# The output bias of a recurrent block: an addition on GpSimd in place of a matmul on TensorE

## The chip, the cores and the metric

The kernel runs on one core of one Trainium2 chip. The metric is the device time of one execution in microseconds (us), taken as the median of several runs. The engines of a core are TensorE (PE in the profile, with its weight loads as PEld), VectorE (DVE), ScalarE (ACT), GpSimd (POOL) and SyncE (SP); the last issues DMA transfers. Each has its own queue of instructions, and they wait for each other with semaphores.

## What is computed

The input x has 16 batches of 512 rows of 128 numbers. Each row is normalised to xn. From xn come two results, which are joined at the end:

```python
xn = _layernorm(x, axis=-1)
# recurrent branch: s
z = layernorm(xn) * gamma + beta
g, v = split(z @ in_w + in_b)
v = causal_dwconv(v, dw_w, dw_b) + scan(v, sigmoid(log_decay)) @ mix_w + mix_b
s = xn + (sigmoid(g) * v) @ out_w + out_b
# mixture of 8 experts, the best two for each row: g
g = silu(ffn(xn))
out = x + s * g
```

The `out_b` at the end of `s` is what this case is about: a vector of 128 numbers that is added to each row of s.

## The kernel before, in words

A start phase (to about 97 us) loads all of x, normalises it, and keeps xn in SBUF in the tensor `xn`, 64 tiles of 128 rows, four to a batch; a record of a tile has 128 numbers and five more for the routing. TensorE computes the router's logits, VectorE picks two experts for each row, and GpSimd scatters the records to an array in DRAM that is sorted by expert (`scatter`, L571, one indirect DMA for each of 128 tiles and choices). Not all rows are sorted at once: the batches go in four stages of 3, 4, 5 and 4.

The main phase runs over 142 tiles of sorted rows (`experts_schedule`, L307, eight tiles to an iteration). SyncE loads a tile, TensorE turns it (L1525), ScalarE and VectorE split it into a high and a low half (L805, L1299), TensorE makes the gate and up products with three matmuls of 512 columns each (L1389 to L1391, in the helper `three`), ScalarE applies silu (L838), VectorE multiplies the two (L1363, the hidden product), TensorE turns that (L1556) and multiplies it down (L1566), ScalarE weighs the result (L814), and GpSimd scatters it to the rows' places in DRAM (`scatter_y`, L600, L606), four tiles (a quad) at a time.

Beside eight tiles of the experts runs one batch of the recurrent branch. It is cut into 32 pieces, and each engine has a function `mixer_piece` that says beside which tile a piece stands; the order is written out by hand. For VectorE these are the taps of the convolution (L1218, six for each of two halves, both inputs in SBUF), the scans (L1225), the addition of the mixing product (L1232), the gate (L1243) and, last, `s_out` (L1252). For TensorE the last piece of a batch is `out_product` (L1485): a matmul of bias rows into the bank MC (L1493), and onto it the projection, 16 matmuls (L1497). The bias rows carry out_b in two halves of reduced precision, whose sum is out_b to full precision, and `first_two` picks these two rows. VectorE builds both in the start phase (`mixer_constants`, L1125, from L1133 on). `s_out` adds the bank to the batch's xn in place (L1256); from then on that part of `xn` holds s. It waits for the product and for the batch's scatters to be confirmed (`confirm_batch`, L596), since they read the same records. When it is done, the bank is free for the turning of a later batch's z (`z_turn`, L1440).

GpSimd's order in the main phase is the loop over the 36 quads at L633: first a share of the scatters that the next stage is due (none are left from quad 20 on), then the four result scatters of the quad, each when its tile is weighed. From quad 27 on there are also, after a quad's scatters, the additions of the final stage: `add_x` (L618, L622) and `sum_pairs` (L612, L615) for the batches of the first part. A ring of 16 result tiles lies between ScalarE and GpSimd's scatters.

Of the kernel before, what the change touches and what calls it, by code (L numbers as in the profile page):

```python
# [5 lines left out]
def recurrent_moe_block(nc, x, gamma, beta, in_w, in_b, dw_w, dw_b, log_decay, mix_w, mix_b,  # L6
# [4 lines left out]
    P = 128  # L11
    B, T, D = x.shape
# [69 lines left out]
    with ctx:  # L82
# [16 lines left out]
        bias_rows = sb("bias_rows", [P, S, D], F32R)  # L99
        first_two = sb("first_two", [P, P], F32R)  # L100
# [44 lines left out]
        outb_raw, outb_pick = acc[:, 2 * T + CB * D:2 * T + CB * D + D], chl[:, 1, 0, 0:D]  # L145
# [125 lines left out]
        s_bias = sem("bias_rows_steps")  # L271
# [33 lines left out]
        BIAS_STEPS = 5  # L305
# [62 lines left out]
        def _(sp):  # L368
# [24 lines left out]
            for dst, src in ((route_w[:, :], w_route),  # L393
# [8 lines left out]
                             (outb_raw, out_b.rearrange("(a d) -> a d", a=1)  # L402
# [108 lines left out]
        def _(pool):  # L511
# [87 lines left out]

            def scatter_y(q):  # L600
                if q >= 2:
                    pool.wait_ge(s_ys[q % 2], 16 * QT * (q // 2))
                    pool.sem_inc(s_ysb, 1)
                for t in range(q * QT, min(q * QT + QT, TILES)):
                    pool.wait_ge(s_fye, t + 1)
                    pool.indirect_dma_start(  # L606
                        y_tok[0 if t < PT0[1] else 1],
                        bass.IndirectOffsetOnAxis(ap=to_row[:, t:t + 1], axis=0),
                        y_ring[:, t % RING * D:(t % RING + 1) * D], None
                        ).then_inc(s_ys[q % 2], 16)  # L610
# [22 lines left out]
            for q in range(QUADS):  # L633
                s = next((s for s in range(1, NSTAGES) if done < B0[s + 1] * S * TOPK), None)
                if s is not None:
# [3 lines left out]
                    for n in range(min(burst, left)):  # L639
                        scatter(done)  # L640
                        done += 1
                scatter_y(q)
# [213 lines left out]
        def _(dve):  # L856
# [268 lines left out]
            def mixer_constants():  # L1125
# [7 lines left out]
                bias = Linked(dve, s_bias)  # L1133
                dve.wait_ge(s_const, 2)
                bias(V.tensor_tensor(out=outb_pick, in0=ident[:, 0:1].to_broadcast([P, D]),
                                     in1=ident[:, 1:2].to_broadcast([P, D]), op=ALU.add),
                     wait=False)
                bias(V.tensor_copy(bias_rows[:, 0, :], outb_raw))
                bias(V.tensor_scalar(out=bias_rows[:, 1, :], in0=bias_rows[:, 0, :].bitcast(F32),
                                     scalar1=ident[:, 0:1], scalar2=None, op0=ALU.mult),  # L1140
                     wait=False)
                bias(V.tensor_tensor(out=outb_raw, in0=outb_raw,
                                     in1=bias_rows[:, 0, :].bitcast(F32), op=ALU.subtract))
                bias(V.scalar_tensor_tensor(out=bias_rows[:, 2, :], in0=outb_raw,
                                            scalar=ident[:, 1:2],
                                            in1=bias_rows[:, 1, :].bitcast(F32),
                                            op0=ALU.mult, op1=ALU.add))
                assert bias.n == BIAS_STEPS
                V.tensor_copy(first_two[:, :], outb_pick.bitcast(F32))
                for j in (0, 1, 3):  # L1150
                    last = V.tensor_copy(bias_rows[:, j, :], bias_rows[:, 2, :].bitcast(F32))
                last.then_inc(s_bias, 1)
# [99 lines left out]
            def s_out(b):  # L1252
                dve.wait_ge(s_o, b + 1)
                dve.wait_ge(s_scb, b + 1)
# [130 lines left out]
        def _(pe):  # L1385
# [31 lines left out]
            def count(r):  # L1417
# [5 lines left out]
                if r == len(ROUTES) - 1:  # L1423
                    pe.wait_ge(s_bias, BIAS_STEPS + 1)
# [60 lines left out]
            def out_product(b):  # L1485
# [5 lines left out]
                if not past(b):  # L1491
                    pe.wait_ge(s_bias, BIAS_STEPS + 1)
                mm(banks[MC][:, :], first_two[:, :],  # L1493
                   bias_rows[:, :, :].rearrange("p j d -> p (j d)"), start=True, stop=False)
                for j in range(S):
                    for c in range(CB):
                        last = mm(banks[MC][:, j * D:(j + 1) * D],  # L1497
                                  gated[:, c, j * P:(j + 1) * P], outw[:, c, :],
                                  start=False, stop=(j == S - 1 and c == CB - 1))
# [108 lines left out]
```

## Time and profile before

| what | value |
|---|---|
| median of 3 runs | 678.39 us (678.34 to 680.41) |
| the profiled execution: its own time | 678.04 us |
| its span in the profile | 676.2 us |
| mean granted TensorE clock | 0.979 of full speed |
| GpSimd's indirect DMAs of results (L606) | 142, 1172 ns each |
| GpSimd waiting for ScalarE's weighed result (L814) before them | 152.9 us in all |
| taps on VectorE (L1218) | 192, 775 ns each on average |

How to read the profile: it holds one execution, all times in us from the start of the span unless marked ns. Busy time counts an engine's instructions, not its waits. The chain of waits is followed back from the last instruction: at each step to what released it, or to the instruction before it on its engine; each piece of it has a start and a length, and the lengths add up to the span. In rows in order of time, brackets give the idle time of the engine before an instruction and what ended it. Matmuls overlap in TensorE's pipeline, and their ends are modelled.

### The profile page before, as it was taken

How to read it: one execution, taken by the hardware profiler on the slowest of the kernel's cores; microseconds unless marked ns; L12 is line 12 of the kernel's file. 1: busy time of each engine (PE TensorE's matmuls, PEld its weight loads, DVE VectorE, ACT ScalarE, POOL GpSimd, SP SyncE). 2: the span in 40 equal slices, each digit the busy share in tenths (PEclk: the TensorE clock that was granted, in tenths of full speed). 3: DMA queues.
4: the chain of work that ended last, by engine and by line, in shares of the span. 5: the costliest groups of instructions: out<-in, count | busy, mean ns of one | idle time of the engine just before them, and what ended most of it. 6: DMA issues, size and time to landing. Idle time of an engine off the chain costs nothing.

```text
span 676.2 us, 14731 instructions
## 1 busy us (share of the span) xinstructions
PE 586.6 (87%) x3624; PEld 513.5 (76%) x3625; DVE 500.2 (74%) x1116; ACT 405.1 (60%) x901; POOL 378.5 (56%) x342
## 2 busy tenths in 40 slices
PE   2555638979899999999999999999999999999950
PEld 2555627858788888888888889888888878787940
DVE  6855667777877778687877778786877788987523
ACT  3565637636566666675757666665757566564631
POOL 3257671767766667776545557532323344757643
PEclk9999999979999999999999999999999999999985
DMA  8934521122212211221111111211111422546453
GB/s 202 276 113 145 100 72 39 59 64 66 68 49 61 57 52 53 76 63 56 52 42 49 48 48 56 59 36 28 40 32 41 158 64 68 175 147 196 134 188 116
DMA packets 68392, 58.25 MB, mean 86 GB/s; under 512 B 10272, under 2 KB 59552, under 8 KB 68352
## 3 DMA queue, kind: packets, MB, share of 16 engines
q1 hardware_dynamic: 59200, 38.64, 21.2%
q0 software_dynamic: 9152, 19.13, 8.6%
q8 instruction: 19, 0.31, 0.2%
q14 instruction: 21, 0.17, 0.1%
HBM read 33.48 MB, written 24.26 MB: 85 GB/s over the span
## 4 chain that ended last, share of the span: by engine, by line
PE 74%; DVE 14%; issue 4%; ACT 3%; SPq 1%; POOL 1%; DMA 1%; POOLq 0%; DVEq 0%; ACTq 0%
PE bank L1566 16%; PE bank L1389 13%; PE bank L1391 13%; PE bank L1390 12%; PE bank L1556 8%; PE bank L1497 4%; DVE acc_gates L1218 2%; PE bank L1406 2%; PE bank L1525 2%; PE bank L1398 2%; DVE work L1363 1%; DVE vpad L1225 1%; ACT xn L666 1%; PE bank L1447 1%; POOL y L622 1%
## 5 line engine op out<-in xcount | busy, mean ns | idle before, releaser
L606 POOL DMA_INDIRECT y_tok<-work,to_row x142 | 166.5, 1172 | 177.1 <-ACT work L814 152.9
L577 POOL DMA_INDIRECT sorted_x<-xn,rows x128 | 138.5, 1082 | 42.5 <-issue 41.3
L1566 PE MATMUL bank<-dn_w,hid_t 128*128 x1136 | 150.4, 275 | 1.1 <-ACT work L814 1.0
L1218 DVE SCALAR_TENSOR_TENSOR acc_gates<-vpad,params,acc_gates 128x512 f32<-128x512 f32 (+1 forms) x192 | 148.8, 775 | 1.2
L1566 PEld LDWEIGHTS bank<-dn_w,hid_t 128*128 128x128 f32 x1136 | 138.1, 192 | 1.8 <-issue 1.8
L1389 PE MATMUL bank<-gu_w,xhl 128*128 x284 | 126.4, 445 | 10.2 <-DVE work L1363 7.7
L845 ACT ACTIVATE hid_t<-bank 128x512 f32<-128x512 f32 x142 | 84.6, 596 | 71.9 <-PE bank L1556 71.5
L1363 DVE TENSOR_TENSOR work<-work,bank 128x512 f32<-128x512 f32 x142 | 97.3, 685 | 27.9 <-PE bank L1391 16.5
L1391 PE MATMUL bank<-gu_w,xhl 128*128 x284 | 112.7, 397 | 0.0
L1390 PE MATMUL bank<-gu_w,xhl 128*128 x284 | 112.2, 395 | 0.0
L1299 DVE TENSOR_TENSOR xhl<-bank,xhl 128x128 fp32r<-128x128 f32 x142 | 40.7, 287 | 84.7 <-ACT xhl L805 84.4
L805 ACT ACTIVATE xhl<-bank 128x128 fp32r<-128x128 f32 x142 | 38.8, 273 | 88.4 <-PE bank L1525 88.4
L838 ACT ACTIVATE work<-bank 128x512 f32<-128x512 f32 x142 | 84.6, 596 | 11.9 <-PE bank L1391 6.7
L1556 PE MATMUL bank<-ident,work 128*128 128x128 f32 x568 | 85.5, 273 | 0.0
L1556 PEld LDWEIGHTS bank<-ident,work 128*128 128x128 f32 x568 | 70.4, 141 | 17.0 <-issue 0.4
L1389 PEld LDWEIGHTS bank<-gu_w,xhl 128*128 128x128 f32 x284 | 54.0, 190 | 26.1 <-issue 17.4
L1391 PEld LDWEIGHTS bank<-gu_w,xhl 128*128 128x128 f32 x284 | 53.9, 190 | 12.3
L1390 PEld LDWEIGHTS bank<-gu_w,xhl 128*128 128x128 f32 x284 | 54.5, 192 | 5.7
L814 ACT ACTIVATE work<-bank,w_slot 128x128 f32 (+1 forms) x142 | 51.9, 366 | 5.0 <-PE bank L1566 2.8
L1525 PE MATMUL bank<-ident,work 128*128 128x128 f32 x142 | 39.3, 277 | 12.0 <-DMA work<-sorted_x 9.3
L1225 DVE TENSOR_TENSOR_SCAN vpad<-params,vpad 128x512 f32<-128x512 f32 x32 | 38.9, 1216 | 0.0
L765 ACT ACTIVATE chl<-vpad 128x512 fp32r<-128x512 f32 x32 | 20.1, 627 | 22.4 <-DVE vpad L1225 22.4
(174 smaller groups left out, 896.9 us busy)
## 6 DMA issues: line engine op xcount, KB each, us to landing
work<-sorted_x SPq DMA_DIRECT2D x142, 66.5 KB, 1.9
y<-y_tok SPq DMA_DIRECT2D x12, 512.0 KB, 5.9
xn<-in_L_attn_x_dram SPq DMA_DIRECT2D x8, 512.0 KB, 7.2
y<-in_L_attn_x_dram SPq DMA_DIRECT2D x16, 256.0 KB, 3.2
out_dram<-y SPq DMA_DIRECT2D x16, 256.0 KB, 2.2
y_tok<-work,to_row POOLq DMA_INDIRECT x142
work<-in_L_ffn_Wg_dram SPq DMA_DIRECT2D x8, 256.0 KB, 4.3
work<-in_L_ffn_Wu_dram SPq DMA_DIRECT2D x8, 256.0 KB, 4.4
```

The source lines that it names most:

```text
L577: pool.indirect_dma_start(sorted_x[part_of(b)], bass.IndirectOffsetOnAxis(ap=rows[:, k, t:t + 1], axis=0), records[:, t, :], None).then_in ...
L606: pool.indirect_dma_start(y_tok[0 if t < PT0[1] else 1], bass.IndirectOffsetOnAxis(ap=to_row[:, t:t + 1], axis=0), y_ring[:, t % RING * D: ...
L838: act.activation(silu_h[:, k % 2, :], banks[GP][:, :], ACT.Silu).then_inc(s_fs, 1)
L845: act.activation(hid_t[:, (k - 1) % 2, :], banks[HT][:, :], ACT.Copy).then_inc(s_fht, 1)
L1218: V.scalar_tensor_tensor(out=a, in0=vpad[:, c, k:k + T], scalar=dww_c[:, c * K + k:c * K + k + 1], in1=a, op0=ALU.mult, op1=ALU.add).then_ ...
L1363: V.tensor_tensor(out=h, in0=h, in1=banks[UP][:, :], op=ALU.mult).then_inc(s_fh, 1)
L1389: mm(out_ps, stat[0], mov[0], start=start, stop=False)
L1390: mm(out_ps, stat[0], mov[1], start=False, stop=False)
L1391: return mm(out_ps, stat[1], mov[0], start=False, stop=stop)
L1525: nc.tensor.transpose(banks[XT][:, 0:P], x_slots[:, k, 0:D], ident[:, :]).then_inc(s_fx, 1)
L1556: last = nc.tensor.transpose(banks[HT][:, n * P:(n + 1) * P], silu_h[:, par, n * P:(n + 1) * P], ident[:, :])
L1566: last = mm(banks[YP][:, 0:D], hid_t[:, par, n * P:(n + 1) * P], dn_w[:, bass.ds(w + n * D, D)], start=(n == 0), stop=(n == HB - 1))
```

## The change

`out_b` is kept in SBUF as a tile of 128 equal rows, `out_bias`. For each batch, GpSimd adds it to the batch's part of `xn` (`add_out_bias`, one instruction for four tiles of 128 x 128), in the loop over quads: in every second quad, q = 1, 3, ... 31 for batches 0 to 15, after that quad's share of scatters and ahead of its result scatters. It waits until the batch's scatters are confirmed and until ScalarE has read the batch's xn for the recurrent branch (`s_z`). `s_out` then waits for that addition in place of the confirmed scatters. The bias matmul, the two tensors that it needed and VectorE's steps that built them are gone; the projection's first matmul for each tile now starts its own part of the bank. TensorE's last count of the start waits for the constants' third step in place of the bias steps.

```diff
--- before.py
+++ after.py
@@ -96,8 +96,7 @@
         gated = sb("gated", [P, CB, T])
         blank_tiles = gated[:, :, :].rearrange("p c t -> p (c t)")[:, 0:BLANKS * REC] \
             .rearrange("p (j c) -> p j c", c=REC)
-        bias_rows = sb("bias_rows", [P, S, D], F32R)
-        first_two = sb("first_two", [P, P], F32R)
+        out_bias = sb("out_bias", [P, D])
         ident = sb("ident", [P, P])
         route_w = sb("route_w", [P, E])
         rows = sb("rows", [P, TOPK, NS], U32)
@@ -142,7 +141,6 @@
         z = sb("z", [P, T])
         inw_raw, mixw_raw = gates[:, 0:2 * H], gates[:, 2 * H:2 * H + CB * H]
         outw_raw = acc[:, 2 * T:2 * T + CB * D]
-        outb_raw, outb_pick = acc[:, 2 * T + CB * D:2 * T + CB * D + D], chl[:, 1, 0, 0:D]
         xn_t = [vpad[:, 0, 0:T], vpad[:, 1, 0:T]]
         tri_r = sb("tri_r", [P, 2, P], F32R)
         tri, ones_r = tri_r[:, 0, :], tri_r[:, 1, :]
@@ -268,7 +266,7 @@
         s_yl = sem("state_lo")
         s_mx = sem("mix_product")
         s_gv = sem("gated_sum")
-        s_bias = sem("bias_rows_steps")
+        s_bias = sem("out_bias_added")
         s_o = sem("out_product")
         s_s = sem("s_ready")
 
@@ -302,7 +300,6 @@
                 self.engine.wait_ge(self.counter, self.n)
 
         WEIGHT_STEPS = 6
-        BIAS_STEPS = 5
 
         def experts_schedule(fori, step):
 
@@ -399,7 +396,7 @@
                              (dwb_c, dw_b.rearrange("(c p) -> p c", p=P)),
                              (mixb_c, mix_b.rearrange("(c p) -> p c", p=P)),
                              (ld_c, log_decay.rearrange("(c p) -> p c", p=P)),
-                             (outb_raw, out_b.rearrange("(a d) -> a d", a=1)
+                             (out_bias[:, :], out_b.rearrange("(a d) -> a d", a=1)
                               .to_broadcast([P, D]))):
                 with nc.allow_non_contiguous_dma(reason="a few small parameters"):
                     sp.dma_start(dst, src).then_inc(s_params, 16)
@@ -597,6 +594,16 @@
                 pool.wait_ge(s_sc[b % 2], 16 * TOPK * S * (b // 2 + 1))
                 pool.sem_inc(s_scb, 1)
 
+            def add_out_bias(b):
+
+                pool.wait_ge(s_scb, b + 1)
+                pool.wait_ge(s_z, S * (b + 1))
+                v = x_of(b)
+                nc.gpsimd.tensor_tensor(out=v, in0=v, in1=out_bias[:, :]
+                                        .rearrange("p (j d) -> p j d", j=1)
+                                        .to_broadcast([P, S, D]), op=ALU.add
+                                        ).then_inc(s_bias, 1)
+
             def scatter_y(q):
                 if q >= 2:
                     pool.wait_ge(s_ys[q % 2], 16 * QT * (q // 2))
@@ -639,6 +646,8 @@
                     for n in range(min(burst, left)):
                         scatter(done)
                         done += 1
+                if q % 2 == 1 and q // 2 < B:
+                    add_out_bias(q // 2)
                 scatter_y(q)
                 b = 2 * (q - FIN_QUAD)
                 if 0 <= b - 2 < FIN_IN:
@@ -1130,26 +1139,6 @@
                 step(V.tensor_tensor(out=addb_c, in0=dwb_c, in1=mixb_c, op=ALU.add))
                 step(V.tensor_scalar(out=bias_c[:, 0:CB], in0=bias_c[:, 0:CB], scalar1=0.5,
                                      scalar2=None, op0=ALU.mult))
-                bias = Linked(dve, s_bias)
-                dve.wait_ge(s_const, 2)
-                bias(V.tensor_tensor(out=outb_pick, in0=ident[:, 0:1].to_broadcast([P, D]),
-                                     in1=ident[:, 1:2].to_broadcast([P, D]), op=ALU.add),
-                     wait=False)
-                bias(V.tensor_copy(bias_rows[:, 0, :], outb_raw))
-                bias(V.tensor_scalar(out=bias_rows[:, 1, :], in0=bias_rows[:, 0, :].bitcast(F32),
-                                     scalar1=ident[:, 0:1], scalar2=None, op0=ALU.mult),
-                     wait=False)
-                bias(V.tensor_tensor(out=outb_raw, in0=outb_raw,
-                                     in1=bias_rows[:, 0, :].bitcast(F32), op=ALU.subtract))
-                bias(V.scalar_tensor_tensor(out=bias_rows[:, 2, :], in0=outb_raw,
-                                            scalar=ident[:, 1:2],
-                                            in1=bias_rows[:, 1, :].bitcast(F32),
-                                            op0=ALU.mult, op1=ALU.add))
-                assert bias.n == BIAS_STEPS
-                V.tensor_copy(first_two[:, :], outb_pick.bitcast(F32))
-                for j in (0, 1, 3):
-                    last = V.tensor_copy(bias_rows[:, j, :], bias_rows[:, 2, :].bitcast(F32))
-                last.then_inc(s_bias, 1)
 
             def mixer_ready():
                 dve.wait_ge(s_lg, B)
@@ -1251,7 +1240,7 @@
 
             def s_out(b):
                 dve.wait_ge(s_o, b + 1)
-                dve.wait_ge(s_scb, b + 1)
+                dve.wait_ge(s_bias, b + 1)
                 v = x_of(b)
                 V.tensor_tensor(out=v, in0=v, in1=by_row(banks[MC][:, :]), op=ALU.add
                                 ).then_inc(s_s, 1)
@@ -1421,7 +1410,7 @@
                 if r:
                     pe.wait_ge(s_place, r)
                 if r == len(ROUTES) - 1:
-                    pe.wait_ge(s_bias, BIAS_STEPS + 1)
+                    pe.wait_ge(s_prep, 3)
                 mm(counts(r)[0], ones_r, picked[:, 0:gw], start=True, stop=True)
                 mm(counts(r)[1], tri, picked[:, 0:gw], start=True, stop=True).then_inc(s_cnt, 1)
 
@@ -1488,15 +1477,11 @@
                     pe.wait_ge(s_zl, b + 2)
                 else:
                     pe.wait_ge(s_s, b)
-                if not past(b):
-                    pe.wait_ge(s_bias, BIAS_STEPS + 1)
-                mm(banks[MC][:, :], first_two[:, :],
-                   bias_rows[:, :, :].rearrange("p j d -> p (j d)"), start=True, stop=False)
                 for j in range(S):
                     for c in range(CB):
                         last = mm(banks[MC][:, j * D:(j + 1) * D],
                                   gated[:, c, j * P:(j + 1) * P], outw[:, c, :],
-                                  start=False, stop=(j == S - 1 and c == CB - 1))
+                                  start=(c == 0), stop=(c == CB - 1))
                 last.then_inc(s_o, 1)
 
             def mixer_piece(b, n):
```

## Rows read from the trace of the kernel before

**Rows 1.** The page's part 1: busy us, share, instructions.

```profile
PE 586.6 (87%) x3624; PEld 513.5 (76%) x3625; DVE 500.2 (74%) x1116; ACT 405.1 (60%) x901; POOL 378.5 (56%) x342
```

**Rows 2.** Busy us by stretch (start:end, length), then granted clock, DMA.

```profile
169.00:181.00 12.00, 9.65 (x62) 7.80 (x60) 11.23 (x36) 7.95 (x19) 9.26 (x10) 1.00 0.22 66
181.00:544.00 363.00, 363.00 (x2334) 319.82 (x2335) 281.28 (x543) 236.24 (x530) 199.02 (x170) 1.00 0.19 55
...
563.00:583.00 20.00, 19.26 (x124) 15.99 (x122) 18.28 (x33) 13.27 (x30) 12.27 (x9) 1.00 0.44 132
```

**Rows 3.** The chain of waits, 283 to 316 us: start, step, what.

```profile
285.08 0.23 PE bank L1493
285.31 1.78 PE bank L1497 x16
...
294.26 0.23 PE bank L1389
...
315.73 0.23 PE bank L1493
```

**Rows 4.** VectorE in order of time, 70 to 100 us (start, us, what).

```profile
77.54 0.29 DVE L1135 TENSOR_TENSOR chl<-ident 128x128 fp32r<-128x128 f32 x1
...
79.05 0.49 DVE L1151 CAST bias_rows<-bias_rows 128x128 fp32r<-128x128 f32 x3
...
83.92 2.36 DVE L947 TENSOR_TENSOR gu_w<-work,gu_w 128x1024 fp32r<-128x1024 f32 x2 [4.37 <-ACT gu_w L678]
```

**Rows 5.** Instructions of line 622: ns min/median/max, first and last start.

```profile
L622 POOL TENSOR_TENSOR y<-y x12: 1261/1282/1336, 563.5 to 643.7; 128x512 f32<-128x512 f32 x12
```

**Rows 6.** GpSimd in order of time, 140 to 300 us.

```profile
145.51 1.45 POOL L606 DMA_INDIRECT y_tok<-work,to_row  x1 [2.12 <-DMA sorted_x<-xn,rows]
...
168.75 1.04 POOL L577 DMA_INDIRECT sorted_x<-xn,rows  x1 [0.31 <-issue]
...
274.36 0.96 POOL L606 DMA_INDIRECT y_tok<-work,to_row  x1 [0.30 <-issue]
```

**Rows 7.** VectorE in order of time, in the long stretch.

```profile
290.68 0.66 DVE L1256 TENSOR_TENSOR xn<-xn,bank 128x512 f32 x1
...
292.23 0.69 DVE L1363 TENSOR_TENSOR work<-work,bank 128x512 f32<-128x512 f32 x1
...
532.73 0.29 DVE L1299 TENSOR_TENSOR xhl<-bank,xhl 128x128 fp32r<-128x128 f32 x1 [2.26 <-ACT xhl L805]
```

**Rows 8.** GpSimd in order of time, 540 to 676 us.

```profile
544.15 2.53 POOL L615 TENSOR_TENSOR y<-y 128x512 f32<-128x512 f32 x2
...
570.56 3.43 POOL L615 TENSOR_TENSOR y<-y 128x512 f32<-128x512 f32 x2
...
574.14 1.25 POOL L606 DMA_INDIRECT y_tok<-work,to_row  x1 [0.16 <-issue]
```

**Rows 9.** VectorE in order of time, 541 to 620 us.

```profile
544.69 2.55 DVE L1248 TENSOR_TENSOR chl<-vpad,chl 128x512 fp32r<-128x512 f32 x1
...
569.37 1.78 DVE L1218 SCALAR_TENSOR_TENSOR acc_gates<-vpad,params,acc_gates 128x512 f32<-128x512 f32 x1
...
571.08 0.67 DVE L1363 TENSOR_TENSOR work<-work,bank 128x512 f32<-128x512 f32 x1
...
572.98 1.56 DVE L1218 SCALAR_TENSOR_TENSOR acc_gates<-vpad,params,acc_gates 128x512 f32<-128x512 f32 x1
...
575.05 1.52 DVE L1218 SCALAR_TENSOR_TENSOR acc_gates<-vpad,params,acc_gates 128x512 f32<-128x512 f32 x2
...
581.26 1.14 DVE L1319 SCALAR_TENSOR_TENSOR weighed<-mask,work 128x8 f32<-128x8 f32 x1
...
613.26 1.40 DVE L1312 TENSOR_TENSOR mask<-work,tile_code 128x8 f32<-128x8 f32 x1
```

**Rows 10.** VectorE in order of time, 140 to 200 us.

```profile
148.98 0.69 DVE L1232 TENSOR_TENSOR acc_gates<-acc_gates,bank 128x512 f32<-128x512 f32 x1 [1.80 <-PE bank L1391]
...
171.53 1.54 DVE L1218 SCALAR_TENSOR_TENSOR acc_gates<-vpad,params,acc_gates 128x512 f32<-128x512 f32 x2
```

## The prediction

> **What bounds the kernel now.** I read the shares of the engines first. TensorE is busy 87% of the span, VectorE 74%, GpSimd 56% [rows 1]: TensorE is the first suspect, but an average hides the stages. The busy time by stretch settles where the suspicion holds. From 181 to 544 us TensorE is busy for all of the 363 us: each of its instructions that goes there shortens the run by its own step. From 169 to 181 us and from 563 to 583 us it is not full, and VectorE is nearly full instead (11.23 of 12 us, 18.28 of 20 us) [rows 2]; a stretch like the latter comes once more, from 597 to 617 us. So there are three short places where a VectorE delay is paid in full, and one long one where TensorE time is.
>
> The chain of waits says what the bias product costs there. Its matmul is 0.23 us of the chain, ahead of 16 projection matmuls of 1.78 us [rows 3]. (The duration that the profile gives for one matmul is longer, as matmuls overlap in a pipeline; the chain's step is what the next instruction waits for, and the step is what I use.)
>
> **The change, part by part.**
>
> *Removed from TensorE:* one matmul for each of 16 batches, 16 x 0.23 = 3.7 us. It stands on the chain in the long stretch; in the VectorE-bound places the chain still goes through the projection before VectorE takes over, so a projection that ends 0.23 us sooner also starts VectorE's part sooner. I take all of it: **-3.7 us**. Its weight load went beside other matmuls: 0.
>
> *Removed from VectorE's start:* the bias steps, from 77.54 to 79.5 us. Behind them VectorE stands idle for 4.37 us until ScalarE has written the next expert's weights [rows 4]. That wait becomes 6.4 us long; 0. If ScalarE were no longer late, at most the 2.0 us would come back. The late count's wait on the bias constants moves to a counter that was complete before them, and out_b's load only changes its destination: 0 for both.
>
> *Added to GpSimd:* 16 additions of 128x512. The nearest rows are its additions at the end, 1.26 to 1.34 us each, 1.28 in the middle [rows 5]; both operands in SBUF and the same shape, so 16 x 1.28 = 20 us of GpSimd time. GpSimd has the time (44% of the span is idle). What is queued behind each addition is the next four row scatters and the next batches' scatters. Are those late for somebody? VectorE's final s addition for a batch comes long after: in the tightest place, batch 4's, GpSimd reaches the spot at 274.36 us [rows 6], and VectorE wants the result at 290.68 us [rows 7], 16 us later. Where scatters to the next stage are due, the addition stands behind them in its quad. The scatters of results have a ring of four quads. Price of the new waits: 0; it would be up to 1.3 us for a stage whose tiles are loaded late.
>
> *The price that is not in GpSimd's own time* is what its addition does to VectorE. Here the rows of the end are plain, because GpSimd adds there already:
> - Two GpSimd additions run from 544.15 for 2.53 us [rows 8]. A VectorE subtraction with both inputs in SBUF, begun at 544.69, takes 2.55 us [rows 9]: it ends only after both.
> - The tap at 569.37 takes 1.78 us, the one at 572.98 takes 1.56; two unhindered taps together take 1.52. So they lose 1.0 and 0.8 us. The product at 571.08, of which one input is in PSUM, takes 0.67 as always [rows 9].
> - It goes both ways: two GpSimd additions at 570.56 between those taps take 3.43 us, not 2.53 [rows 8].
>
> So an addition holds up VectorE instructions with two SBUF inputs, by at most its own 1.28 us, and they hold it up. I price the 16 by where they land.
>
> - *Batch 0* (at 145.51 [rows 6]): VectorE then waits 1.80 us for TensorE before 148.98 [rows 10]. 0.
> - *Batch 1.* GpSimd ends the quad's scatters at 168.75 + 1.04 = 169.8 us [rows 6], and is by then late by batch 0's addition and by what VectorE holds that up, 1.3 to 1.8 us: it adds from some 171.3 to 172.6. At 171.53 VectorE has two taps in a row [rows 10], in the stretch where it is full. Bounds 0 and 1.28 us; the tap rows lost 0.8 and 1.0 with fewer such instructions next to them, so **+1.2**.
> - *Batches 2 to 9.* VectorE is delayed by 0.5 to 1.28 us, but TensorE works through it if VectorE is ahead by more. The tightest spot: VectorE's hidden product from 292.23, over at 292.9 [rows 7], frees the bank for TensorE's up product, on the chain at 294.26 [rows 3]: 1.3 us of room, or 1.1 with the handover. Most delays fit; batches 5 to 9 may stick out by about 0.1 us. Bounds 0 and 8 x 1.28 = 10 us; near the lower: **+0.4**.
> - *Batches 10 to 13.* No scatters stand in front any more, so GpSimd adds straight after the quad before, where VectorE has two taps and then waits 2.26 us (before 532.73, the same once per batch) [rows 7]. 0.
> - *Batches 14 and 15* land right behind the pair of additions of the final stage, at 574.14 us [rows 8] and at the same place one batch later. The tap begun at 572.98 still runs to 574.54, so the addition goes from there to 575.8, and the tap due at 575.05 [rows 9] is held for 0.7 us, on the chain. Twice 0.7 is 1.5. But GpSimd's scatters then end later too, and the additions that today hold a VectorE instruction of eight columns (1.14 us at 581.26, 1.40 at 613.26 [rows 9], nearly all of it waiting) may begin after it: about one half of these stalls would go. Bounds -0.8 (both go) and +2.6 (neither goes, and two whole additions are lost); I take **+0.9**, 1.5 less a half of one stall.
>
> Sum: -3.7 + 1.2 + 0.4 + 0.9 = **-1.2 us**. Against the profiled execution that is 678.04 - 1.2 = 676.8 us (its span of 676.2 has 1.8 us around it). The median of the runs, 678.39, is 0.35 us above that execution, so I forecast 677.2 us.
>
> The price of a collision is also a matter for the notes. The Trainium skill ("SBUF — State Buffer", section "Who interferes with whom") calls the shared port an exclusive lock, held for the whole instruction, with the order of issue deciding who blocks. Taken at its worst, with GpSimd always first, the three places on the chain would cost 3 x 1.28 = 3.8 us, and the sum would be +0.5 us with batches 2 to 9 as above; going by the rows that lost 0.7 to 1.2 us it is -1.2. The trace agrees with the lock (2.55 us beside 2.53), and also shows partial losses, 0.8 and 1.0 us.
>
> **The rivals.**
>
> *A, the collisions cost nothing that lasts.* The additions fall between VectorE's two-input instructions, or the two stalls of the final stage go away both, and the delay of batch 1 is made up. For it: VectorE is idle 26% of the span, and the order among the two engines is a matter of tenths. Against it: VectorE is at 11.23 of 12 us where batch 1's falls [rows 2]. Time: 678.4 - 3.7 = 674.7 us.
>
> *B, slower: the delay reaches TensorE in the long stretch.* Place: batches 2 to 9, at the bank that the hidden product frees. It decides where VectorE comes over 1.1 us late: one whole addition, 1.28, is just over. If instructions queue behind one another (tap, scan, ScalarE's copy of the scan, its silu) so that 0.8 us of each of the eight is lost, that is 6.4 us in place of 0.4. With batch 1's 1.2 and the final stage's 1.5: -3.7 + 6.4 + 2.7 = +5.4, 683.8 us. Against it: GpSimd's last-stage additions today cost TensorE under 1 us in the 20 us from 563 [rows 2].
>
> *C, the change does nothing to the end.* The 0.23 us are the modelled end of a matmul, and the first projection matmul waits for its own weights just as long. For it: nothing but that ends on TensorE are modelled. Against it: a full TensorE with the step in the chain. Then 678.4 + 2.5 = 680.9 us with the same collisions, or 678.4 without.
>
> **How the numbers follow.** My forecast has 0.52, A 0.28, B 0.10, C 0.10. About 0.3%, 2.0 us, is what a measurement of this kernel can tell from no change: faster means under 676.35, slower above 680.4 us. The forecast's spread (batch 1 from 0 to 1.28, the final stage from -0.8 to +2.6) lies mostly inside, 0.05 of it below. A is below; B is above; C is split, 0.03 above. So faster 0.33, same 0.54, slower 0.13. A range for 8 in 10 must take in A's 674.7 and the upper bounds of the forecast, -3.7 + 1.3 + 1.0 + 2.6 = +1.2 (679.6), and a part of C: 674.4 to 680.3. The likeliest case by itself spans 675.5 to 679.0.
>
> **What would show it.** In the changed kernel the gaps between the chain's projections in the long stretch should shrink by 0.23 us per batch, from the 30.65 us between 285.08 and 315.73 [rows 3] to 30.42. GpSimd should show 16 additions of 1.26 to 1.8 us. Near 171 and 575 us and one batch after that, taps of over 1.2 us should stand beside them; in the long stretch such taps should be there too with TensorE still full. I am wrong if TensorE shows idle time between 181 and 544 us (B), if the taps near 171 us keep 0.76 us each (A), or if the gap per batch stays as it is (C).

## The result, and the profile after

The changed kernel takes 680.73 us in the median of 22 runs (678.75 to 683.57). The kernel before takes 678.37 us (22 runs, 677.23 to 680.69), run beside it on the same chip. The ratio is 1.0031, with an interval of 1.0018 to 1.0044: about 2.4 us slower, where 1.2 us less had been forecast. 680.73 is also above the upper end of the range, 680.3.

The page of the changed kernel (its profiled execution took 682.08 us), the shares of the engines and the granted clock in 40 slices:

```profile
span 680.3 us, 14722 instructions
...
PE 587.5 (86%) x3608; PEld 511.2 (75%) x3609; DVE 512.7 (75%) x1107; ACT 405.0 (60%) x901; POOL 394.2 (58%) x358
...
PEclk9999999989899999999999999999999999899985
```

Beside [rows 1], TensorE has 16 instructions fewer, VectorE 9 fewer and GpSimd 16 more. VectorE has fewer instructions and yet is busy 12.5 us longer: these are instructions that stand and wait for something. The shares themselves have hardly moved, so where the time went must be read by stretch, as in [rows 2]:

```profile
169.00:182.00 13.00, 9.89 (x59) 7.79 (x58) 12.32 (x37) 8.30 (x19) 10.37 (x11) 1.00 0.20 59
182.00:184.00 2.00, 2.00 (x8) 1.53 (x7) 1.49 (x4) 0.00 (x0) 1.42 (x2) 0.70 0.26 68
184.00:186.00 2.00, 2.00 (x10) 1.80 (x9) 1.24 (x2) 0.48 (x1) 1.67 (x2) 0.50 0.35 102
186.00:544.00 358.00, 357.51 (x2297) 313.06 (x2297) 288.09 (x537) 234.00 (x525) 206.80 (x180) 1.00 0.19 55
...
563.00:583.00 20.00, 19.71 (x132) 16.71 (x130) 18.47 (x32) 13.02 (x29) 12.62 (x9) 1.00 0.45 135
...
585.00:587.00 2.00, 1.47 (x4) 1.19 (x5) 2.00 (x6) 0.92 (x4) 0.26 (x1) 0.65 0.14 39
587.00:589.00 2.00, 2.00 (x6) 1.60 (x5) 2.00 (x2) 0.00 (x0) 2.00 (x2) 0.50 0.42 128
```

Two things are new. In the long stretch TensorE, which had been busy for all of it, stands still for 0.49 us by the profile. And the granted clock drops to 0.50, the lower of its two levels (1.2 GHz), in two places where the profile of before shows full clock: from about 182.8 and from about 585.6 us, for 3.4 us each, both right behind a wait of TensorE. These clock falls look like the obvious culprit; the experiments give them a small part only.

**The collisions.** GpSimd's additions of the changed kernel (L602) in order of time, for batches 1, 5, 9, 14 and 15, with one addition of the final stage (L629) among them:

```profile
171.83 1.19 POOL L602 TENSOR_TENSOR xn<-xn,out_bias 128x512 f32<-128x512 f32 x1
...
298.59 1.21 POOL L602 TENSOR_TENSOR xn<-xn,out_bias 128x512 f32<-128x512 f32 x1
...
426.25 1.20 POOL L602 TENSOR_TENSOR xn<-xn,out_bias 128x512 f32<-128x512 f32 x1
...
575.18 1.65 POOL L602 TENSOR_TENSOR xn<-xn,out_bias 128x512 f32<-128x512 f32 x1
...
583.39 1.29 POOL L629 TENSOR_TENSOR y<-y 128x512 f32<-128x512 f32 x1
...
610.36 1.65 POOL L602 TENSOR_TENSOR xn<-xn,out_bias 128x512 f32<-128x512 f32 x1
```

And VectorE's instructions next to them, in order of time (the taps are L1207 now, the steps with eight columns L1301 and L1308, the one with four L1317):

```profile
171.01 2.56 DVE L1207 SCALAR_TENSOR_TENSOR acc_gates<-vpad,params,acc_gates 128x512 f32<-128x512 f32 x2
...
298.71 1.65 DVE L1207 SCALAR_TENSOR_TENSOR acc_gates<-vpad,params,acc_gates 128x512 f32<-128x512 f32 x1
...
425.74 1.74 DVE L1308 SCALAR_TENSOR_TENSOR weighed<-mask,work 128x8 f32<-128x8 f32 x1
...
576.29 1.87 DVE L1207 SCALAR_TENSOR_TENSOR acc_gates<-vpad,params,acc_gates 128x512 f32<-128x512 f32 x2
...
582.85 1.87 DVE L1308 SCALAR_TENSOR_TENSOR weighed<-mask,work 128x8 f32<-128x8 f32 x1
...
617.24 0.16 DVE L1301 TENSOR_TENSOR mask<-work,tile_code 128x8 f32<-128x8 f32 x1
...
618.33 1.59 DVE L1317 TENSOR_TENSOR w_slot<-weighed 128x4 f32<-128x4 f32 x1
```

Two taps that take 1.54 us in [rows 10] take 2.56 beside the addition of batch 1. One tap beside batch 5's takes 1.65. A step of eight columns, 0.17 us when nothing is in its way, takes 1.74 beside batch 9's and ends at 427.48, with the addition (427.45). Beside batches 6 to 8 it is the step before that one, 1.42 us each; the one of batch 6:

```profile
320.15 1.42 DVE L1301 TENSOR_TENSOR mask<-work,tile_code 128x8 f32<-128x8 f32 x1
```

The Trainium skill ("SBUF — State Buffer", section "Who interferes with whom") has VectorE instructions with two SBUF inputs contend with GpSimd instructions that read SBUF, one fully blocking the other. The trace agrees: beside the additions of out_b the losses run from 0.34 us (576.29, two taps) to 1.57 us (425.74).

**How a held tap comes to stop TensorE.** ScalarE of the changed kernel in order of time, behind the tap at 298.71, then TensorE with its waits in brackets:

```profile
303.32 0.63 ACT L774 ACTIVATE chl<-vpad 128x512 fp32r<-128x512 f32 x1 [1.55 <-DVE vpad L1214]
303.86 0.58 ACT L847 ACTIVATE work<-bank 128x512 f32<-128x512 f32 x1
```

```profile
181.50 0.49 PE L1378 MATMUL bank<-gu_w,xhl 128*128 x1 [1.78 <-DVE work L1352]
...
304.71 0.49 PE L1378 MATMUL bank<-gu_w,xhl 128*128 x1 [0.19 <-issue]
...
428.30 0.50 PE L1378 MATMUL bank<-gu_w,xhl 128*128 x1 [0.30 <-DVE work L1352]
...
585.53 0.76 PE L1378 MATMUL bank<-gu_w,xhl 128*128 x1 [1.23 <-DVE work L1352]
```

The tap is followed on VectorE, four instructions on, by the scan (L1214). ScalarE copies the scan's result (L774) and does the silu (L847) only behind that copy. While the copy waits 1.55 us (0.94 in the kernel without additions), the silu, whose input is ready, stands behind it, and TensorE's next gate product needs the bank that the silu reads. The profile puts the 0.19 us before that product down to "issue"; that it is the silu follows from the times, as it ends at 304.44 and the product starts at 304.71. This is the queue that rival B had named: tap, scan, ScalarE's copy, its silu.

### The profile page after: what moved, and what is told of

Read it like the earlier page. It is cut to its first block, busy times and chain, and to the rows that moved or that the text cites. A ratio compares the mean times of both kernels' runs of the same rounds, so it can differ in the third digit from the quotient of the medians.

```text
span 680.3 us, 14722 instructions
## 1 busy us (share of the span) xinstructions
PE 587.5 (86%) x3608; PEld 511.2 (75%) x3609; DVE 512.7 (75%) x1107; ACT 405.0 (60%) x901; POOL 394.2 (58%) x358
## 4 chain that ended last, share of the span: by engine, by line
PE 73%; DVE 14%; issue 5%; ACT 3%; SPq 1%; DMA 1%; POOL 1%; POOLq 0%; DVEq 0%; ACTq 0%
PE bank L1551 16%; PE bank L1378 13%; PE bank L1380 12%; PE bank L1379 12%; PE bank L1541 8%; PE bank L1482 4%; DVE acc_gates L1207 3%; PE bank L1395 2%; PE bank L1510 2%; PE bank L1387 2%; DVE work L1352 1%; DVE vpad L1214 1%; ACT xn L675 1%; PE bank L1436 1%; DMA acc_gates<-in_L_attn_out_w_dram 1%
## 5 line engine op out<-in xcount | busy, mean ns | idle before, releaser
L574 POOL DMA_INDIRECT sorted_x<-xn,rows x128 | 135.6, 1059 | 42.4 <-issue 42.1
L1207 DVE SCALAR_TENSOR_TENSOR acc_gates<-vpad,params,acc_gates 128x512 f32<-128x512 f32 (+1 forms) x192 | 159.0, 828 | 1.2
L847 ACT ACTIVATE work<-bank 128x512 f32<-128x512 f32 x142 | 84.6, 596 | 11.7 <-PE bank L1380 6.3
L1510 PE MATMUL bank<-ident,work 128*128 128x128 f32 x142 | 39.2, 276 | 12.9 <-DMA work<-sorted_x 9.4
L1214 DVE TENSOR_TENSOR_SCAN vpad<-params,vpad 128x512 f32<-128x512 f32 x32 | 38.9, 1216 | 0.0
L774 ACT ACTIVATE chl<-vpad 128x512 fp32r<-128x512 f32 x32 | 20.0, 626 | 23.7 <-DVE vpad L1214 23.7
```

What stands on the lines that cost most here:

```text
L574: pool.indirect_dma_start(sorted_x[part_of(b)], bass.IndirectOffsetOnAxis(ap=rows[:, k, t:t + 1], axis=0), records[:, t, :], None).then_in ...
L847: act.activation(silu_h[:, k % 2, :], banks[GP][:, :], ACT.Silu).then_inc(s_fs, 1)
L1207: V.scalar_tensor_tensor(out=a, in0=vpad[:, c, k:k + T], scalar=dww_c[:, c * K + k:c * K + k + 1], in1=a, op0=ALU.mult, op1=ALU.add).then_ ...
L1510: nc.tensor.transpose(banks[XT][:, 0:P], x_slots[:, k, 0:D], ident[:, :]).then_inc(s_fx, 1)
```

## The experiments

Below, "drift" is a time difference in us between two profiled executions at the start of VectorE's hidden product of the same tile. All drifts are taken against the kernel without additions (no_add, the first experiment). One row for every eight tiles; "at" is the time of that tile in no_add:

```
tile  at     before after after_third kept_matmul writes_only move_three best_places best_fill_more
  7  126.4   -1.95  -1.57   -1.72       -1.80       0.06       -1.92      -1.66       -1.92
 15  163.8   -1.01  -1.53   -0.63       -0.63       0.10       -1.92      -1.64       -3.46
 23  197.5   -0.75   1.12    1.04        2.95       0.12       -1.93      -1.62       -3.48
 47  289.0   -0.17   1.15    1.18        3.68       0.29       -1.84      -1.62       -3.47
 55  319.5    0.02   2.81    2.84        5.32       0.34       -0.14      -1.62       -3.47
 79  410.9    0.61   2.11    2.16        4.88       0.50       -0.77      -1.62       -3.48
 87  441.3    0.80   2.78    2.83        5.76       0.55       -0.14      -1.62       -3.47
111  532.5    1.39   2.78    2.83        6.35       0.71       -0.14      -1.59       -3.45
119  564.7    1.49   2.74    2.79        6.47       0.67        0.41      -1.01       -2.95
127  597.2    1.76   5.40    3.89        7.81       0.73        1.13      -1.01       -2.98
135  628.0    2.00   5.96    4.45        8.61       0.77        1.11      -1.00       -2.96
```

A column that stays level pays nothing there. The first row holds a clock fall that only no_add and writes_only have (105.7 to 109.2 us, ahead of tile 7), so all others begin 1.6 to 2.0 us ahead. The kernel before and after_third have a fall of the same length in the same place (some 6.8 us from 143 to 150 us) and no other up to 650 us, so their two columns compare without the clock.

**1. No additions (no_add): the matmul's price by itself.** GpSimd only counts up, and s is without out_b.

```diff
-                nc.gpsimd.tensor_tensor(out=v, in0=v, in1=out_bias[:, :]
...
-                                        ).then_inc(s_bias, 1)
+                pool.sem_inc(s_bias, 1)
```

> The changed kernel with GpSimd's 16 additions left out (out_b is not added at all; GpSimd only signals), so it shows the removed matmul alone. Theory 1 (the removal brings its 3.7 us; three additions, of batches 1, 14 and 15, lengthen stretches in which VectorE is the bound, and the longer stalls of TensorE then bring its clock down): 674.7 us, 3.7 under the kernel before, and no stretch at the lower clock near 184 or 587 us. Theory 2 (the removal brings nothing, the additions cost 2.3 us): 678.4 us. Theory 3 (the removal brings 3.7 us, but all additions of the long stretch cost TensorE a little): 674.7 us as well.

Measured: 675.98 us, 0.9958 (0.9943 to 0.9973) of before, 1.3 us above the expected 674.7. The projections on its chain of waits:

```profile
285.48 1.79 PE bank L1478 x16
...
315.93 1.79 PE bank L1478 x16
```

They are 30.45 us apart, against 30.65 in [rows 3]. So a matmul of bias rows costs 0.20 us per batch, 0.19 to 0.20 in every batch of the drift from tile 23 to 111, and the additions give back more than all of it: 680.73 - 675.98 = 4.8 us.

**2. Additions and a matmul (kept_matmul).** The matmul back in its place, with a product that the projection overwrites:

```diff
+                mm(banks[MC][:, :], mixw[:, 0, 0, 0:P], gu_w[:, 0:T], start=True, stop=True)
                 for j in range(S):
```

> The changed kernel with its additions, and with a matmul of 512 columns put back in the old place (its result is overwritten by the projection). Theory 1: the additions at their full price, 680.7 + 3.7 = 684.4 us. Theory 2: 680.7 us, as the matmul costs nothing. Theory 3: 684.4 us.

Measured: 684.58 us, 1.0087 (1.0071 to 1.0104); the two theories that gave 684.4 hold. Matmul and additions add up, 3.9 us above the changed kernel; additions that slow VectorE do not hide the matmul. How near it came to 684.4 is in part luck: from tile 23 to 111 this matmul costs about 0.15 us per batch, and the column has a clock fall (1.66 us, between tiles 20 and 21) that after_third has not.

**3. Three additions moved (move_three).** Batch 1's one quad later, those of 14 and 15 to the end of the scatters of the quad before:

```diff
-                if q % 2 == 1 and q // 2 < B:
+                if q % 2 == 1 and q // 2 < B and q // 2 != 1 and q // 2 < 14:
                     add_out_bias(q // 2)
+                if q == 4:
+                    add_out_bias(1)
                 scatter_y(q)
+                if q in (28, 30):
+                    add_out_bias(q // 2)
```

> The changed kernel with three of its 16 additions elsewhere in GpSimd's order: batch 1's one quad later (ahead of the result scatters of quad 4), those of batches 14 and 15 ahead of the final stage's additions of quads 28 and 30 and not behind them. Theory 1: all but some tenths of the removal's gain is left, 675.2 us, between 674.5 and 676.2, no VectorE tap held near 171, 576 and 611 us, no lower clock there. Theory 2: 680.7 us less what the three collisions cost without the clock, about 679. Theory 3 (the other 13 additions carry the loss): 679.5 us or above.

Measured: 677.85 us, 1.0005 (0.9991 to 1.0019): 2.9 us back, but above the 674.5 to 676.2 of theory 1. Its column shows why. Batch 1's addition is free at its new place (-1.92, -1.93). Those of 14 and 15 lose 0.54 and 0.72 us at theirs (tiles 111 to 127). And the step of 1.70 at batches 5 and 6 (tiles 47 to 55) is still there, with a net 1.79 us lost over batches 2 to 9 (tiles 23 to 111). So the long stretch is not nearly free.

**4. A write in place of the addition (writes_only).** GpSimd waits for the same and is busy 0.85 us (an addition takes 1.19), but reads nothing from SBUF, and s is without out_b:

```diff
+        unread = sb("unread", [P, 880])
...
-                nc.gpsimd.tensor_tensor(out=v, in0=v, in1=out_bias[:, :]
...
-                                        ).then_inc(s_bias, 1)
+                if b:
+                    pool.wait_ge(s_bias, b)
+                nc.gpsimd.memset(unread[:, :], 0.0).then_inc(s_bias, 1)
```

> The changed kernel with each of GpSimd's 16 additions replaced by a fill of 128x880 with zeros into a tile that nobody reads (about 0.9 us of GpSimd, writing SBUF and reading none; out_b is not added). If the additions cost by holding the SBUF inputs of VectorE (theory 1), this is as fast as without additions, 676.0 us, and its taps near 171 us keep 0.76 us. If they cost by making GpSimd late (theory 4: the scatters behind them, or the final stage's additions), it stays above 679 us.

Measured: 676.48 us, 0.9975 (0.9962 to 0.9988). GpSimd's writes of batches 1 and 2, and then VectorE's taps beside them:

```profile
172.18 0.85 POOL L604 MEMSET unread<- 128x880 f32 x1
...
200.29 0.87 POOL L604 MEMSET unread<- 128x880 f32 x1
```

```profile
172.65 1.54 DVE L1206 SCALAR_TENSOR_TENSOR acc_gates<-vpad,params,acc_gates 128x512 f32<-128x512 f32 x2
...
200.40 0.74 DVE L1206 SCALAR_TENSOR_TENSOR acc_gates<-vpad,params,acc_gates 128x512 f32<-128x512 f32 x1
```

The first write runs to 173.03, over the start of the taps, and the two taps keep their 1.54 us; the second lies over a whole tap, which keeps its 0.74. The drift grows by 0.05 us per batch, without steps. GpSimd's own time and the lateness of the scatters behind it are therefore worth at most that; the price of the addition comes with its reading. On this the Trainium skill ("SBUF — State Buffer", section "Who interferes with whom": "not with one that only writes it") agrees with the run.

**5. All additions at free places (best_places).** The same 16 additions, most of them moved to where VectorE, behind the instructions that are held, would wait anyway:

```diff
+            ADD_AHEAD, ADD_BEHIND = {1: 0, 4: 1}, {4: (2,), 6: (3,), 8: (4, 5), 12: (6,), 14: (7,), 16: (8,), 18: (9,), 20: (10,), 22: (11,), 24: (12,), 26: (13, 14), 28: (15,)}
...
-                if q % 2 == 1 and q // 2 < B:
-                    add_out_bias(q // 2)
+                if q in ADD_AHEAD:
+                    add_out_bias(ADD_AHEAD[q])
                 scatter_y(q)
+                for b in ADD_BEHIND.get(q, ()):
+                    add_out_bias(b)
```

> The changed kernel with its additions moved in GpSimd's order to the place where VectorE has two taps and then waits 2.26 us, right behind the result scatters of an even quad (batch 0 stays, batch 1 ahead of quad 4; batches 2, 3 behind quads 4, 6; 4 and 5 behind 8; 6 to 9 behind 12 to 18; 10 to 12 behind 20 to 24 as before; 13 and 14 behind 26; 15 behind 28). Theory 1 with the places found in the runs so far: against the kernel before, -3.2 for the matmul, +0.5 for batch 15 and +0.3 for the pairs, so 676.0 us, between 675.2 and 677.2; no steps at batches 5 to 9. If the additions of the long stretch cost wherever they are, it is no better than with three of them moved, 677.9 us.

Measured: 676.71 us, 0.9975 (0.9959 to 0.9991), 4.0 us under the changed kernel. Its projections on the chain:

```profile
283.86 1.79 PE bank L1485 x16
...
314.31 1.79 PE bank L1485 x16
```

30.45 us, as without any additions. The column is level from tile 7 to 111; one loss is left, 0.58 us at tile 119. The new places are not free of collisions. GpSimd's addition of batch 2, and then VectorE's two taps beside it and its next instruction:

```profile
191.24 1.19 POOL L602 TENSOR_TENSOR xn<-xn,out_bias 128x512 f32<-128x512 f32 x1
```

```profile
191.19 2.59 DVE L1210 SCALAR_TENSOR_TENSOR acc_gates<-vpad,params,acc_gates 128x512 f32<-128x512 f32 x2
194.74 0.29 DVE L1291 TENSOR_TENSOR xhl<-bank,xhl 128x128 fp32r<-128x128 f32 x1 [0.96 <-ACT xhl L817]
```

The taps lose 1.05 us here too (2.59 against 1.54), but behind them VectorE still waits 0.96 us for ScalarE, so nothing is late. Same instructions, same number, another place: so it is the place that costs.

**6. The clock (fill_two, after_again, after_third, best_fill, best_fill_more).** TensorE gets matmuls that nobody reads ahead of the two waits behind which the clock fell (tiles 20 and 124), once and, to see how far executions differ, again (fill_two_again); the changed kernel itself is run twice more.

```diff
+                        if ends and half:
+                            for n in range({20: 8, 124: 6}.get(i, 0)):
+                                mm(banks[MC][:, 0:3 * P], xhl[:, k % 2, 0, :], gu_w[:, 0:3 * P],
+                                   start=True, stop=True)
```

> The changed kernel with matmuls that compute nothing of use in two of TensorE's stalls (8 of 384 columns in the middle of the fifth tile step beside batch 1, 6 in that beside batch 14), into a bank that is free there. It adds work in the stall and takes nothing away, so by collisions alone it is no faster. If the fall of the clock after these stalls is a cost of its own (theory 1), the granted clock stays at the upper level near 184 and 587 us and the time falls by up to 3 us, to 678 us; if the lower clock was a chance of that one profiled execution, it stays at 680.7 us.

> The changed kernel with idle matmuls in two stalls, once more, beside the changed kernel itself in the same call. Both profiled executions of the changed kernel show two falls of the clock that the first profile with idle matmuls does not, 1.6 and 1.5 us each. If these falls are in every execution of the changed kernel, this is faster by some 3 us, 677.8 us. If they are in some executions only, or the clock falls elsewhere instead, it is faster by less than 1.5 us, 679.5 to 680.6 us.

> The changed kernel once more, for a second profile. If the lower clock near 184 and 587 us comes with the longer stalls in every execution, it is there again in both places and the profiled execution is near 682 us. If it is a matter of the execution, one or both are missing, and the profiled execution is nearer to the median of 680.7 us or under it.

> The changed kernel a third time, to stand beside the run before this one: 680.7 us, and for the theory that the falls of the clock vary between executions, a profile in which at least one of the two near 184 and 587 us is missing.

Measured: fill_two 680.40 us, 1.0022 (1.0011 to 1.0033), and 680.01, 1.0021 (1.0006 to 1.0037); the changed kernel 680.80, 1.0038 (1.0023 to 1.0053), and 680.90, 1.0052 (1.0036 to 1.0067). Full clock at both places in both profiles of fill_two, and a gain of only 0.3 us (against 680.73) and 0.9 us (against after_third): the expected 3 us are not there. The second profile of the changed kernel (after_again) has both falls again, but the third (after_third) shows why filling them brought so little, busy time by stretch around the two places:

```profile
176.00:188.00 12.00, 9.72 (x54) 7.50 (x53) 10.06 (x26) 6.00 (x15) 9.36 (x9) 1.00 0.21 63
583.00:592.00 9.00, 7.61 (x39) 5.93 (x40) 8.90 (x13) 4.59 (x11) 6.76 (x6) 1.00 0.36 105
```

(third column from the end: the granted clock.) Full clock there as well, without any filling: the falls differ between executions of the same program. Each run's mean granted clock, taken beside its time, sorts them. A fall of 3.4 us at half speed takes 3.4 / 2 / 680 = 0.0025 off that mean. Mean time of the runs in each group (their count):

```
mean granted clock  0.980 and over   0.977-0.979    0.976 and under   all
before               677.57 (41)     678.21 (18)     680.01 (22)     678.38
after (all three)    679.32  (7)     680.85 (26)     682.81 (13)     681.17
no_add               674.70  (5)     676.10  (3)     677.10  (4)     675.85
best_places          675.46  (5)     676.99  (4)     678.32  (3)     676.68
fill_two (both)      678.84  (7)     680.48 (17)        -            680.00
best_fill_more       673.40  (6)        -               -            673.40
```

At equal clock the changed kernel is slower by 1.75, 2.64 and 2.80 us; weighted by its own runs that is 2.55 of the 2.79 us between the means. The shift between the groups, which is the clock's part of the difference, is then about 0.2 us (0.6 if weighted by the runs of before, and 1.0 if only the runs of the highest clock are compared, of which the changed kernel has seven). The kernel before has falls too, at other places; in its own profile this one, busy time by stretch:

```profile
143.00:145.00 2.00, 0.26 (x1) 0.27 (x2) 1.78 (x8) 0.14 (x1) 0.39 (x1) 0.50 0.10 34
145.00:147.00 2.00, 2.00 (x5) 1.55 (x6) 1.64 (x4) 0.00 (x0) 1.45 (x1) 0.50 0.14 33
```

So the clock is worth something to any version, and 0.2 to 1.0 us of this comparison. On top of best_places, best_fill puts 20 such matmuls at tile 12, and best_fill_more 9 more at tile 20:

```diff
-                            for n in range({20: 8, 124: 6}.get(i, 0)):
+                            for n in range({12: 20, 20: 9}.get(i, 0)):
```

> The kernel of the run before this one, with 20 matmuls of 384 columns that compute nothing of use in the stall of TensorE from 140.5 to 144.7 us (the fifth tile step beside batch 0), behind which every profile so far shows the lower clock for 3.4 or 6.8 us. If the stall brings the clock down, it stays at the upper level there, and the time falls by 1.7 to 3.4 us against that run, to some 673.5 us. If the clock falls there for another reason, the time is the same or longer by some tenths.

> The additions at their better places, idle matmuls in the stall near 141 us, and 9 more in the stall near 180 us, where the profile with the first 20 showed the lower clock instead. If the fall there came from that stall, no lower clock is left between 103 and 650 us and the time is 1.5 us under that run, 673.1 us; if the clock falls at another place again, it stays at 674.6 us.

Measured: best_fill 674.62 us, 0.9944 (0.9923 to 0.9965), with the fall at 145 us gone but one at 178.3 us in its profile instead; best_fill_more 673.35 us, 0.9928 (0.9906 to 0.9949), six runs from 673.15 to 673.71. Its stretches:

```profile
143.00:151.00 8.00, 7.67 (x43) 6.41 (x42) 6.29 (x15) 2.21 (x7) 5.34 (x6) 1.00 0.27 72
176.00:188.00 12.00, 11.79 (x67) 9.95 (x67) 9.05 (x23) 6.41 (x18) 9.69 (x10) 1.00 0.22 67
583.00:592.00 9.00, 9.00 (x60) 7.88 (x59) 8.06 (x12) 5.66 (x12) 5.85 (x6) 1.00 0.73 228
```

Full clock from 97 to 650 us, and runs within 0.6 us of each other. This version beats both kernels: it keeps the change, at other places. The kernel before was not run with such matmuls, so how much of the gain they would bring there is not shown; without them the change at its better places is 1.1 us (by the medians) to 1.7 us (by the ratio) under the kernel before.

## Why the prediction was wrong

- **The matmul, -3.7: mis-sized.** 0.19 to 0.20 us per batch, 16 x 0.195 = 3.1 us. The step of 0.23 in the chain was not all won; the period fell from 30.65 to 30.45, not to 30.42. Rival C (nothing won) falls: at equal clock, no_add is 2.1 to 2.9 us under before.
- **VectorE's start, 0, and batch 0, 0: right** within some tenths. At tile 7 the changed kernel is 0.2 to 0.4 us later than before; why stays open. From tile 7 to 15 before drifts by 0.94 and after_third by 1.09: 0.15 us at most for batch 0.
- **GpSimd's lateness, 0: right.** At most 0.05 us per batch (writes_only), and nothing beside batches 10 to 13 with the additions themselves.
- **Batch 1, +1.2: the size near, in part by luck.** In the first profile it went as said: the two taps lost 1.0 us, and the drift from tile 15 to 23 is 1.0 once its clock fall (1.6 us) is taken off. In after_again and after_third GpSimd is some tenths earlier against VectorE, and its addition holds a scan of eight columns, 0.17 us by itself, while the taps keep their 1.54. From after_third, GpSimd, then VectorE:

```profile
171.46 1.21 POOL L602 TENSOR_TENSOR xn<-xn,out_bias 128x512 f32<-128x512 f32 x1
```

```profile
170.91 1.80 DVE L1076 TENSOR_TENSOR_SCAN y<-params,y 128x8 f32<-128x8 f32 x1
...
173.59 1.54 DVE L1207 SCALAR_TENSOR_TENSOR acc_gates<-vpad,params,acc_gates 128x512 f32<-128x512 f32 x2
```

The drift there is 1.67 us. The scan alone loses 1.63, so an addition holds an instruction by more than "at most its own 1.28 us", the bound that the text had drawn from taps.

- **Batches 2 to 9, +0.4: the step that failed.** The drift from tile 23 to 111 is 2.78 - 1.12 = 1.66 us in after, 1.79 in after_third. What failed is "the tightest spot": the room of 1.1 us was read correctly where it was read, but a tighter spot comes once in each batch. In the kernel before, the hidden product, and then the up product that needs its bank:

```profile
425.10 0.69 DVE L1363 TENSOR_TENSOR work<-work,bank 128x512 f32<-128x512 f32 x1 [0.63 <-ACT work L838]
```

```profile
426.29 0.40 PE L1389 MATMUL bank<-gu_w,xhl 128*128 x1
```

From 425.79 to 426.29 that is 0.50 us of room, handover included. Batches 2 to 4 meet only the roomy places: they are late by 0.6 to 1.0 us and lose next to nothing (1.12 to 1.15). Batches 6 to 8 hold a step of eight columns, the hidden product is 1.2 us late, and 0.2 us of each stays; this is the "about 0.1 us" that the text had. Batches 5 and 9 meet this tile step, the one at its gate product (which there starts 0.45 us behind the silu whose bank it needs, 302.48 to 302.93 in before), the other at its up product. Batch 5's addition holds a tap ahead of the scan, the delay goes through the copy and the silu, and 0.44 of 0.6 us stays. Batch 9's holds a step of eight columns right ahead of the hidden product: 0.67 of 0.84 us stays. So rival B's mechanism was the true one, at a quarter of its price (1.7 of 6.4), since three of the eight fit and three more nearly do. The 0.49 us of idle TensorE understate it, as the ends of matmuls are modelled: TensorE's turning of a tile (L1510) is 1.11 us behind no_add at tile 25 and 2.78 at tile 89.

- **Batches 10 to 13, 0: right.** 2.78 at tile 87, 2.78 at tile 111.
- **Batches 14 and 15, +0.9: mis-sized, 1.62** (after_third, tiles 111 to 135). The first loss, a tap pair held, was 0.34 (1.87 against 1.52 us [rows 9]), less than the 0.7 taken. What failed is "about one half of these stalls would go". The final stage's addition also moved later. For batch 14 it holds the same step of eight columns for longer: 1.87 us at 582.85 where it was 1.14 [rows 9]. For batch 15 the old stall of 1.40 is gone (617.24), as said, but a later step, at 618.33, takes 1.59. A stall of this kind moves with the addition that makes it.
- **The clock: no term in the sum.** Visible in two of three profiles of the changed kernel, at 1.5 to 1.6 us a fall, and yet worth only some 0.2 to 1.0 us of the difference, as before pays for such falls too.

The columns of before and after_third, which compare without the clock, add up to the result: +0.38 us up to tile 15, then -3.01 for the matmul (15 batches), +1.67, +1.79 and +1.62 give +2.45 at tile 135, where the prediction had -1.2. The medians differ by 2.4, which speaks for the lower end of the clock's part.

Of the signs named ahead: taps near 171 us over 1.2 us (in the first profile only; in the others the scan stands in their place), 16 additions of 1.19 to 1.65 us, TensorE idle between 181 and 544 us. The last was the sign for B. A, collisions that cost nothing, falls by no_add: the additions cost 4.8 us.

## What to carry to other kernels

Work moved to an engine with time to spare is not free if it reads SBUF next to VectorE instructions with two SBUF inputs: place each piece where VectorE waits anyway behind the instructions that are held, and price each place by its own rows. When the slack of a delayed instruction is looked up, follow every queue that it feeds to the end, and at every step of the cycle: the spot that looks tightest may have a tighter one a few tiles on. And a conspicuous feature of one profile, such as a clock fall, is not the cause of a difference until several executions of both versions have been compared.

## What was not expected of the hardware

- A VectorE step of eight or four columns, 0.15 to 0.17 us by itself, took 1.42 to 1.87 us beside a GpSimd addition. At 582.85 and 425.74 it begins some 0.5 us ahead of the addition with which it ends. Whether the addition holds the port before its recorded start, or is recorded late, stays open.
- Executions of one program differ in where the clock falls: the changed kernel showed full clock at 182 and 585 us in one profile of three. Where TensorE's waits were filled (best_fill_more), the spread of the runs shrank from 4.8 us (after, 22 runs) to 0.6 (6 runs).
- The reading makes the price: 0.85 us of writing by GpSimd beside VectorE's taps cost them nothing.
